# A mixture stage whose second product runs transposed, in split halves

### What does this kernel compute?

```python
def _moe_layer(x, rw, rb, g, b, w1, b1, w2, b2):
    logits = jnp.einsum('bsh,he->bse', x, rw) + rb
    probs = jax.nn.softmax(logits, axis=-1)
    vals, idx = jax.lax.top_k(probs, K)                      # K = 2
    vals = vals / vals.sum(axis=-1, keepdims=True)
    mu = x.mean(axis=-1, keepdims=True)
    xc = x - mu
    xhat = xc * jax.lax.rsqrt((xc * xc).mean(axis=-1, keepdims=True) + EPS)
    xe = xhat[None] * g[:, None, None, :] + b[:, None, None, :]
    h = jax.nn.gelu(jnp.einsum('ebsh,ehf->ebsf', xe, w1) + b1[:, None, None, :], approximate=False)
    y = jnp.einsum('ebsf,efh->ebsh', h, w2) + b2[:, None, None, :]
    expert_out = x[None] + y
    comb = jnp.einsum('bsk,bske->bse', vals, jax.nn.one_hot(idx, E, dtype=x.dtype))
    return jnp.einsum('bse,ebsh->bsh', comb, expert_out)
```

### What does the change do?

- `project` now loads the second weights and streams the activation in 512 columns, so its result comes out with the features on the partitions. It is split as the first product is: two matmuls of each block with the high part of the activation, one with its low part.
- The high part `h_hi` is made by a second Gelu from the same PSUM bank; the low part `h - h_hi` by ten subtractions on VectorE and six on GpSimd in a step.
- A matmul with a selecting matrix spreads an expert's weights over all partitions of one PSUM bank (`weight_ring`), ScalarE copies them out (`spread`), VectorE multiplies them in (`weight`), GpSimd adds the four experts, TensorE turns the sum back (`turn_out`) and VectorE adds it to the tokens (`add_out`) in the next step.
- All turns share one bank in a fixed order. The norm's scale goes into `w1` once a layer, its shift into the bias; the router's two weights come from Tanh in place of Exp and a division.

The core of the diff; removed lines are in the kernel above and are not repeated.

```diff
...
-    chain.link(dve.tensor_scalar(chosen, rank, 2.0, None, ALU.is_lt))
+    chain.link(dve.tensor_scalar(chosen, rank, 2.0, worth, ALU.is_lt, ALU.mult))
...
+    B2 = E * F
+    ON_POOL = ((0, 1), (1, 1), (1, 2), (2, 1), (3, 1), (3, 2))
+    ON_DVE = tuple((e, f) for e in range(E) for f in range(F) if (e, f) not in ON_POOL)
...
+        turn_bank, weight_ring = bank[0], Ring(sem, "weight", bank[1:2], E)
+        hidden_ring, y_ring = Ring(sem, "hidden", bank[2:6], E * F), Ring(sem, "y", bank[6:8], E)
...
+        def turn_of(kind, s, layer, job):
+            order = ["x", "out", "logits", "xh"] + (["bias"] if kind == "sum" else []) + ["cw"]
+            first = 5 * s + layer + (7 if kind == "split" else 6)
+            return first + (order.index(job) if kind != "last" else 0)
...
+            def sum_biases(layer, turn_):
+                pe.wait_ge(w1_in, 16 * (layer + 1))
+                pe.wait_ge(turn_free, turn_)
+                for e in range(E):
+                    for f in range(F):
+                        last = pe.matmul(turn_bank[:, e * F + f:e * F + f + 1], w1[:, e, f * P:(f + 1) * P],
+                                         k.vec[:, bass.ds(layer * E + (V_B + e), 1)], start=True, stop=True)
+                last.then_inc(turn_full, 1)
...
                 def project(e):
+                    bank, turn_ = weight_ring.job(s, par, e)
+                    pe.wait_ge(weight_ring.free, turn_)
+                    pe.matmul(bank[:, :], select[:, e, :], cwT[par][:, :], start=True, stop=True).then_inc(weight_ring.full, 1)
+                    bank, turn_ = y_ring.job(s, par, e)
+                    pe.wait_ge(y_ring.free, turn_)
+                    pe.wait_ge(w2_split, layer * E + (e + 1))
+                    for f in range(F):
+                        chunk = slice(f * D, (f + 1) * D)
+                        pe.wait_ge(hidden_ring.free, hidden_ring.drained(s, e * F + f))
+                        pe.matmul(bank[:, :], w2_hi[:, e, chunk], h_hi[e % 2][:, f, :], start=(f == 0), stop=False)
+                        pe.matmul(bank[:, :], w2_lo[:, e, chunk], h_hi[e % 2][:, f, :], start=False, stop=False)
+                    for f in range(F):
+                        pe.wait_ge(*low_done(s, e, f))
+                        last = pe.matmul(bank[:, :], w2_hi[:, e, f * D:(f + 1) * D], h_lo[e % 2][:, f, :],
+                                         start=False, stop=(f == F - 1))
+                    last.then_inc(y_ring.full, 1)
+                def job(name):
+                    return turn_of(kind, s, layer, name)
+                more = kind != "last"
+                next_layer = layer + 1 if kind == "split" else layer
                 hidden(0)
+                if more:
+                    turn_x(s + 1, job("x"))
                 hidden(1)
+                turn_out(s, 1 - par, job("out"))
                 project(0)
+                if more:
+                    route(next_layer, job("logits"))
                 hidden(2)
+                if more:
+                    turn_xh(s + 1, job("xh"))
                 project(1)
+                if kind == "sum":
+                    sum_biases(layer + 1, job("bias"))
                 hidden(3)
+                if more:
+                    turn_weights(s + 1, job("cw"))
                 project(2)
                 project(3)
...
+            def copy_weights(par, turn_):
+                act.wait_ge(turn_full, turn_)
+                act.activation(cwT[par][:, :], turn_bank[0:2 * E, :], ACT.Copy).then_inc(turn_free, 1)
...
+            def spread(s, par, e):
+                bank, turn_ = weight_ring.job(s, par, e)
+                act.wait_ge(weight_ring.full, turn_)
+                act.wait_ge(y_ring.free, y_ring.drained(s, e - 2))
+                act.activation(cwb[e % 2][:, :], bank[:, :], ACT.Copy).then_inc(weight_ring.free, 1)
...
                 def gelu(e):
+                    act.wait_ge(y_ring.free, y_ring.drained(s, e - 2))
                     for f in range(F):
+                        bank, turn_ = hidden_ring.job(s, par, e * F + f)
+                        act.wait_ge(hidden_ring.full, turn_)
+                        act.wait_ge(*(low_done(s, e - 1, f) if e else low_done(s - 1, E - 1, f)))
+                        b1 = bias[par][:, e * F + f:e * F + f + 1]
+                        act.activation(h[:, f, :], bank[:, :], ACT.Gelu, bias=b1)
+                        act.activation(h_hi[e % 2][:, f, :], bank[:, :], ACT.Gelu, bias=b1).then_inc(hidden_ring.free, 1)
+                act.wait_ge(bias_sum, s + 1)
                 gelu(0)
+                if more:
+                    copy_x(turn_of(kind, s, layer, "x"))
                 gelu(1)
+                spread(s, par, 0)
                 gelu(2)
+                spread(s, par, 1)
+                if more:
+                    high_x(1 - par, turn_of(kind, s, layer, "xh"))
+                    tanh(s + 1, next_layer)
+                    keep_bias(1 - par, next_layer)
                 gelu(3)
+                if more:
+                    copy_weights(1 - par, turn_of(kind, s, layer, "cw"))
+                spread(s, par, 2)
+                spread(s, par, 3)
...
+            def low(s, e, f):
+                pool.wait_ge(hidden_ring.free, hidden_ring.drained(s, e * F + f))
+                pool.tensor_tensor(h_lo[e % 2][:, f, :], h[:, f, :], h_hi[e % 2][:, f, :].bitcast(F32), ALU.subtract)\
+                    .then_inc(low_pool, 1)
...
+            def body(kind, s, layer, b, par):
+                more = kind != "last"
+                if more:
+                    ln.gpsimd_rstd(pool, s + 1, k.minus_half[:, :])
+                    pool.wait_ge(turn_full, turn_of(kind, s, layer, "x"))
+                low(s, 0, 1)
+                if more:
+                    copy_x((b + 2) % NB)
+                low(s, 1, 1)
+                low(s, 1, 2)
+                low(s, 2, 1)
+                if kind == "split":
+                    pool.wait_ge(w2_in, 16 * (layer + 2))
+                pool.wait_ge(y_ring.free, y_ring.drained(s, 1))
+                pool.tensor_tensor(acc[par][:, :], v[:, 0, :], v[:, 1, :], ALU.add).then_inc(acc_step, 1)
+                low(s, 3, 1)
+                low(s, 3, 2)
+                if kind == "split":
+                    split_w2(layer + 1, 0)
+                pool.wait_ge(y_ring.free, y_ring.drained(s, 2))
+                pool.wait_ge(acc_step, 2 * s + 1)
+                pool.tensor_tensor(acc[par][:, :], acc[par][:, :], v[:, 2, :], ALU.add).then_inc(acc_step, 1)
+                if kind == "split":
+                    split_w2(layer + 1, 1)
+                    split_w2(layer + 1, 2)
+                pool.wait_ge(y_ring.free, y_ring.drained(s, 3))
+                pool.wait_ge(acc_step, 2 * s + 2)
+                pool.tensor_tensor(acc[par][:, :], acc[par][:, :], v[:, 3, :], ALU.add).then_inc(acc_ready, 1)
+                if kind == "split":
+                    split_w2(layer + 1, 3)
...
+            def weigh(n):
+                dve.wait_ge(sigma_ready, n + 1)
+                dve.scalar_tensor_tensor(cw[:, :, :], sigma[:, :, :], 1.0, half[:, :, :], ALU.add, ALU.mult)\
+                   .then_inc(cw_parted, 1)
+                dve.wait_ge(cw_parted, 2 * n + 1)
+                dve.tensor_copy(cw_parts[:, :, 0:E], cw[:, :, :]).then_inc(cw_parted, 1)
+                dve.wait_ge(cw_parted, 2 * n + 2)
+                dve.tensor_tensor(cw_parts[:, :, E:2 * E], cw[:, :, :], cw_parts[:, :, 0:E].bitcast(F32), ALU.subtract)\
                    .then_inc(cw_ready, 1)
+            def low_x(n, par, turn_):
+                dve.wait_ge(turn_full, turn_)
+                dve.wait_ge(x_high, n + 1)
+                dve.tensor_tensor(x_lo[par][:, :], turn_bank[:, :], x_hi[par][:, :].bitcast(F32), ALU.subtract)\
+                   .then_inc(turn_free, 1)
...
+            def split_w1(layer, e, read):
+                g = k.vec[:, bass.ds(layer * E + (V_G + e), 1)]
+                dve.wait_ge(w1_in, 16 * (layer + 1))
                 if read is not None:
+                    dve.wait_ge(hidden_ring.full, read)
+                dve.tensor_scalar(w1_hi[:, e, :], w1[:, e, :], g, None, ALU.mult).then_inc(w1_high, 1)
+                dve.wait_ge(w1_high, layer * E + (e + 1))
+                dve.scalar_tensor_tensor(w1_lo[:, e, :], w1[:, e, :], g, w1_hi[:, e, :].bitcast(F32), ALU.mult, ALU.subtract)\
+                   .then_inc(w1_split, 1)
+            def add_out(turn_, b):
+                dve.wait_ge(turn_full, turn_)
+                dve.tensor_tensor(x_of(b), x_of(b), turn_bank[:, :].rearrange("p (t d) -> p t d", d=D), ALU.add)\
+                   .then_inc(turn_free, 1)
...
+                def weight(e):
+                    bank, turn_ = y_ring.job(s, par, e)
+                    dve.wait_ge(weight_ring.free, weight_ring.drained(s, e))
+                    dve.wait_ge(y_ring.full, turn_)
```

(154 more changed lines are left out.)

263 lines of the change are left out of this document (90 added, 173 removed).

### Where does the old version spend its time?

The page is one execution under the profiler, slowest core; times in us unless marked ns, Lnnn a source line. Parts: engine busy times, 40 slices in busy tenths (PEclk is TensorE's granted clock), DMA queues, the critical chain, the costliest instruction groups (busy, mean ns, idle before and its releaser), DMA issues. The chain is left out here.

```text
span 2544.9 us, 45412 instructions
## 1 busy us (share of the span) xinstructions
PE 2255.7 (89%) x13784; PEld 1596.9 (63%) x13784; DVE 1770.9 (70%) x4779; ACT 1386.0 (54%) x2519; POOL 441.3 (17%) x470
## 2 busy tenths in 40 slices
PE   5888787878998998899999999999998488888878
PEld 3444455543333333699989989899997355556647
DVE  4887888877888886656565655655556677777756
ACT  2444322225777777466555555655555366666654
POOL 1222134430000000110011000110000333333331
PEclk9999889888999999899999999999999699999989
DMA  3000000000000000200000010000000000000001
GB/s 84 0 0 0 1 0 0 0 0 1 1 1 0 1 0 1 67 0 0 16 18 0 0 34 1 0 0 1 0 0 0 17 18 18 22 17 22 21 5 33
DMA packets 22458, 25.58 MB, mean 10 GB/s; under 512 B 4017, under 2 KB 12862, under 8 KB 22334
## 3 DMA queue, kind: packets, MB, share of 16 engines
q1 hardware_dynamic: 18282, 20.78, 3.0%
q10 hardware_dynamic: 4052, 3.39, 0.5%
HBM read 13.67 MB, written 2.10 MB: 6 GB/s over the span
## 5 line engine op out<-in xcount | busy, mean ns | idle before, releaser
L1443 ACT ACTIVATE a_probs<-a_bank 128x512 f32<-128x512 f32 (+3 forms) x1024 | 480.2, 520 | 175.3 <-PE a_bank L1258 84.2
L1837 PE MATMUL moe_bank<-moe_w,moe_hT 128*128 128x128 f32 x4096 | 475.5, 276 | 0.0
L1837 PEld LDWEIGHTS moe_bank<-moe_w,moe_hT 128*128 128x128 f32 x4096 | 467.3, 192 | 2.5
L1889 ACT ACTIVATE moe_hT<-moe_bank,moe_b 128x512 f32<-128x512 f32 x512 | 349.6, 689 | 218.9 <-PE moe_bank L1828 215.4
L1640 DVE TENSOR_REDUCE a_maxima<-a_best_scores 128x2 f32<-128x1024 f32 x256 | 303.5, 1221 | 68.9 <-PE a_best_scores L1237 68.8
L1636 DVE CUSTOM_DVE_ANT_0 a_best_scores<-a_best_scores,a_after_q 128x512 f32<-128x512 f32 (+3 forms) x512 | 239.9, 518 | 122.8 <-PE a_best_scores L1234 114.3
L2013 DVE SCALAR_TENSOR_TENSOR all_xm<-moe_bank,moe_cw,all_xm 128x128 f32 x512 | 143.9, 344 | 208.4 <-PE moe_bank L1837 208.3
L128 POOL TENSOR_TENSOR all_ln_rstd<-all_ln_var,all_minus_half 128x4 f32<-128x4 f32 x75 | 77.3, 1031 | 1029.7 <-DVE all_ln_var L117 1028.4
L1272 PE MATMUL a_bank<-a_probs,a_vaug 128*32 128x512 f32 (+3 forms) x2048 | 239.5, 541 | 9.6 <-ACT a_oT L1405 5.7
L1826 PE MATMUL moe_bank<-moe_xe_hi,moe_w_hi 128*128 128x512 f32 x512 | 211.4, 413 | 5.2 <-DVE moe_xe_lo L1984 3.0
L1827 PE MATMUL moe_bank<-moe_xe_lo,moe_w_hi 128*128 128x512 f32 x512 | 201.2, 393 | 0.0
(11 more groups left out here) (306 smaller groups left out, 3935.6 us busy)
## 6 DMA issues: line engine op xcount, KB each, us to landing
a_k_one<-a_k_st SPq DMA_DIRECT2D x128, 64.0 KB, 2.0
moe_w<-L_ffn_w SPq DMA_DIRECT2D x4, 1024.0 KB, 5.2
out<-all_x SPq DMA_DIRECT2D x8, 256.0 KB, 2.3
load_raw<-L_ffn_We SPq DMA_DIRECT2D x1, 512.0 KB
all_w<-L_ffn_w ACTq DMA_DIRECT2D x2, 256.0 KB
all_w_hidden<-L_attn_W_hidden ACTq DMA_DIRECT2D x1, 256.0 KB
load_raw<-L_attn_qkv_w SPq DMA_DIRECT2D x1, 192.0 KB
load_raw<-L_attn_W_qkv SPq DMA_DIRECT2D x1, 192.0 KB
```

The source lines that it names most:

```text
L1443: act.activation(probs[kt][:, h, weights(kt, rows(kt))], bank[:, rows(kt)], ACT.Exp, scale=SCALE)\
L1837: last = pe.matmul(bank[:, t * P:(t + 1) * P], hT[e % 2][:, f, t * P:(t + 1) * P], w2[wpar][:, e, f, :], start=(f == 0), stop=(f == F - 1))
L1889: act.activation(hT[e % 2][:, f, :], bank[:, :], ACT.Gelu, bias=b1[par][:, e * F + f:e * F + f + 1]).then_inc(to_act.free, 1)
```

### What were the times without the change?

| | |
|---|---|
| time, median of 3 runs | 2555.78 us (2547.31 to 2556.04) |
| the profiled execution's own time | 2546.65 us |
| its span | 2544.9 us |
| mixture stage | about 1029 to 1966 us |
| TensorE busy, over the span | 2255.7 us (89%) |
| VectorE, ScalarE, GpSimd busy | 1770.9 us (70%), 1386.0 us (54%), 441.3 us (17%) |
| from 1400 to 1500 us, inside the stage: TensorE | 100.00 us busy, granted clock 1.00 |
| there: VectorE, ScalarE, GpSimd busy | 60.20 us, 56.44 us, 9.02 us |
| ScalarE table loads in the stage | two in each step, 1.28 us each |

### Faster or slower?

Run time went up by 5.6%.

The changed kernel takes 2698.29 us (median of 4 runs, 2686.96 to 2702.09) against 2552.75 us for the kernel before on the same chip: a ratio of 1.0565, 95% interval 1.0524 to 1.0606. It is 145.5 us slower. The profiled execution has a span of 2693.1 us; its mixture stage lasts from about 1031 to 2116 us, some 1085 us where it was 937.

The account below looks back on a forecast made before the run. ScalarE was to set the pace: 26.5 us of work plus 2.7 and 3.2 idle made 32.4 us a step, 118 us more over 32 steps; with 15 for weights and 5 for clock, 2556 + 138 = 2694 us, range 2635 to 2790.

Parts of the forecast that it names:

- TensorE's work falls from 28.7 to some 26.5 us a step: Mixture stage: four experts' cheaper second products save 3.5 us; selecting and turning back cost about 1.5 us.
- ScalarE's work rises to 26.5 us and sets the pace: Mixture step: 32 Gelus at 0.69 us make 22 us; spreads, copies and small ones bring ScalarE to 26.5 us.
- ScalarE is idle twice, 2.7 and 3.2 us, and a step takes 32.4 us: Mixture step: 2.7 us idle through the router's wait for add_out, 3.2 us through the fourth select's wait for the third spread.
- The terms named for the two: ScalarE's idle times: subtraction, addition 0.7 us each, router 0.95, hidden product 0.7, less spread 0.6; then project(3) 3.0, hidden block 0.7, last spread covering.
- Start and layer changes add 15 us: Preparing and splitting both weights at the start and at three layer changes adds about 15 us.
- A lower clock adds perhaps 5 us: In the new gaps of the mixture stage a lower clock adds perhaps 5 us to the kernel.
- Two table loads may stay in each step: ScalarE path: if Tanh and Gelu need different tables, two loads of 1.28 us stay and add 80 us more.

### Why the prediction held in total, and which of its terms did not

The forecast was 2694 us and slower; measured were 2698.29 us, 145.5 more than before. The main cause is the one that was named: the second product itself got cheaper, but TensorE waits twice in each step for instructions that stand behind ScalarE's doubled Gelus. The router's product waits for VectorE's addition of the turned sum, which stands behind a subtraction that needs the last Gelu of the second expert; the fourth select waits for ScalarE's copy of the third expert's spread weights, which stands behind all Gelus of the fourth. In the changed kernel's trace these waits are 1.87 and 1.29 us in a step of 31.20. With that addition and that copy moved ahead, and no work taken away, the kernel took 2575.09 us, 123 us less, or 119 when each is set against the kernel before timed beside it. With one Gelu instead of two and the orders left alone it took 2562.94 us: without the doubled Gelus the same orders cost little. The waits need both.

That the total came within 5 us is luck. At full clock a plain step grew by 2.48 us, 79 us over 32 steps, where the forecast had 3.7 and 118. The other 66 us, where the forecast had 20, lie in the steps around the layer changes, in steps with a table load and in steps at a lower clock. The layer changes come with bias products, 16 products of one column that fold the norm's shift into the next layer's bias; with one product of 16 columns in their place, on top of the two moves, the kernel took 2557.42 us, 18 us less.

Point by point:

- *TensorE's work falls from 28.7 to some 26.5 us a step.* Too low. With the waits moved away the step is 27.73 us with TensorE busy for all but 0.19 of it, so it saves 1.0 us and not 2.2. By the distances between starts, the second product went from 14.2 to 11.5 us, a saving of 2.7 and not 3.5: it had cost 3.55 us an expert and not 3.65, and the first matmul behind a select starts 0.34 us before the next, not the 0.23 of the others. The four selects take 0.42 us each, and with the turned sum's 0.5 they come to 2.2 us, not 1.5. The turns in between and the first product grew by some 0.4 us. On the other side, 1.1 us of small bias products that the kernel before had in each step are gone, which the forecast did not credit.
- *ScalarE's work rises to 26.5 us and sets the pace.* Both halves wrong, and this is the step that failed. Its busy time in a step is 22.49 us, and it idles 8.7 us. The 0.69 us of a Gelu's row was taken as its price; back to back they start about 0.57 us apart, which over 32 Gelus is 3.8 of the 4.0 us by which the work was put too high. In the kernel before they were also 0.69 us apart, but that was TensorE's rhythm of three products of 0.23 us for each. What sets the pace is TensorE, by its own work and its waits.
- *ScalarE is idle twice, 2.7 and 3.2 us, and a step takes 32.4 us.* The two places and their causes were right: 3.05 us behind the second set of Gelus, and 0.58 + 3.13 around the fourth product. The terms named for the two add up to 2.45 and 3.1 us, a little less than was written. A third wait of 1.95 us, for the fourth expert's first product behind the second product of the second expert, was not seen. But the sum must be made on TensorE: 27.85 of its own work, 1.87 and 1.29 of gaps, 0.19 of a small one, 31.20 in all. Moving the copy alone, and the addition alone, shortened the step at full clock by 1.36 and 1.87 us, about the gaps of TensorE and not the idle time of ScalarE. The length of a step came out within 4% since ScalarE's work was put 4 us too high and its idle time nearly 3 us too low; its growth was put at 3.7 us and measured 2.48.
- *Start and layer changes add 15 us.* Too low: the 5.83 us of bias products were in the diff and were not priced, nor the low clock behind them. A step with them takes 39.38 us. Cutting them, on top of the two moves, gave back 18 us and took the three steps that hold them from 36.1 to 37.7 us down to 29.4. What the splitting of the weights costs was not measured by itself.
- *A lower clock adds perhaps 5 us.* Too low. A plain step whose granted clock is 0.90 takes 33.24 us against 31.20, one at 0.95 31.6 to 32.0. The two moves shorten 32 steps by 31.20 - 27.73 = 3.47 us each at full clock, 111 us, and the kernel by 119 to 123: the other 8 to 12 us are about what plain steps at a lower clock had cost, which the kernel with both moves no longer has. What the layer changes lost to clock comes on top.
- *Two table loads may stay in each step.* They did not: the trace has no load between Tanh and Gelu in a step, only nine in the stage at the first Gelu behind a loop's start. But these nine are not free, as the forecast had them: a step with one takes 32.4 us against 31.2, and with both moves 29.0 against 27.7, some 10 us in all. In the kernel before, where a step had two loads and some had four, steps of either kind took 28.72 us.

So the total was hit by errors of opposite sign: ScalarE's pace too slow, against bias products, table loads and clock too cheap. The kernel's loss is not in the idea of the change: with the orders mended, the new plain step is 1.0 us shorter than the old.

Where the Trainium skill bears on this: its page "ScalarE: Activation LUTs", section "What ACT_TABLE_LOAD costs", says that back-to-back activations overlap by about 93 ns. The trace agrees in kind and shows more: Gelus of 0.68 to 0.81 us start 0.56 to 0.59 us apart, an overlap of 0.10 to 0.24 us; the measurement decides.

### What carries over to other kernels?

The length of a row is not its price: take the distance between starts, and make sure that the engine itself, not its supplier, set that distance. When an engine gets more work but stays below the limit, look through every in-order program for instructions that stand behind that work and that another engine waits for; moving two such instructions here was worth about 120 us, and each alone much less (16 and 56 us, the 16 not clear of noise). Add up waits on the engine that has the least slack, where gaps can be neither hidden nor counted twice, and price every new narrow product: the 16 one-column products are a short loop in the diff and 5.83 us in the trace.

### What did the runs show of the hardware that was not expected?

- Short gaps can cost more than their length. In a step of the changed kernel TensorE's products behind the router's wait of 1.8 us ran at 0.63 us a row instead of 0.39, in the step from 1626.66 to 1661.20 us (granted clock 0.90, which mixes stretches at 2.4 and at 1.2 GHz); in the next step, after a wait of 1.87 us, they did not. With one of the two waits removed 14 or 17 of the 30 whole steps were at 0.95; with both removed the plain steps away from a layer change were at 1.00. What decides between two steps with the same gap these runs do not settle.
- The clock fell during the one-column products even though TensorE was busy: the 5.70 us that they filled had a granted clock of 0.61, the 4.62 us behind them 0.50, which is the level of 1.2 GHz throughout. With both moves the three steps that hold them were at 0.86, 0.91 and 0.91, and all three at 1.00 once one product of 16 columns stood in their place.
- Two gains can add to more than their sum. The copy moved alone shortened a step at full clock by 1.36 us, 44 us over 32 steps, and the kernel by only 16; the addition alone by 1.87, 60 us, and the kernel by 56; both together by 3.47, 111 us, and the kernel by 123. Part of it is the clock, and part that the select's wait grew when only the router's was removed.
